# Graph attention layer with linear attention and routed experts: a new order at the seam of query stage, edge mask and first attention

**Trace summary.** One profiled execution on the slowest core, in us unless ns is written; L12 is line 12 of the kernel. 1 busy time (PEld: TensorE's weight loads), 2 busy tenths in 40 slices (PEclk: granted clock), 3 DMA queues, 4 the chain that ended last, 5 costly groups with the idle time before them and its releaser, 6 DMA issues.

```text
span 1646.6 us, 21916 instructions
## 1 busy us (share of the span) xinstructions
PE 1540.9 (94%) x8496; PEld 1024.6 (62%) x8497; DVE 818.1 (50%) x1541; ACT 322.0 (20%) x481; POOL 252.6 (15%) x236
## 2 busy tenths in 40 slices
PE   3999999999898999999989999999999999999994
PEld 3566666557777899999877555444444444444441
DVE  7765347998875799994897433111111111111111
ACT  2111112001223145570273210100000100000000
POOL 1087820000000000000000027111111111111111
PEclk9999999999999999999999999999999999999997
DMA  8900020000003533323111317925628211614315
GB/s 224 380 2 2 2 61 1 1 1 2 1 1 102 148 101 132 88 55 69 46 46 58 144 36 172 336 69 188 221 62 306 95 49 48 215 42 160 98 30 187
DMA packets 84441, 163.79 MB, mean 99 GB/s; under 512 B 18746, under 2 KB 47152, under 8 KB 84105
## 3 DMA queue, kind: packets, MB, share of 16 engines
q1 hardware_dynamic: 65975, 119.07, 22.2%
q0 software_dynamic: 12128, 23.27, 6.1%
q10 hardware_dynamic: 6258, 20.40, 4.4%
HBM read 127.75 MB, written 37.56 MB: 100 GB/s over the span
## 4 chain that ended last, share of the span: by engine, by line
PE 70%; DVE 11%; DMA 8%; issue 4%; SPq 3%; POOL 1%; DVEq 1%; ACT 1%; ACTq 0%; POOLq 0%
PE bank L787 28%; PE bank L1589 5%; PE bank L1550 5%; PE bank L1365 5%; PE bank L1375 5%; PE bank L1457 5%; PE bank L1512 3%; PE bank L697 2%; SPq L368 2%; DVE arena L2249 2%; PE bank L1393 2%; DVE arena L2218 2%; DMA arena<-out_dram,arena 2%; PE bank L1637 1%; DMA arena<-in_x_dram 1%
## 5 line engine op out<-in xcount | busy, mean ns | idle before, releaser
L787 PE MATMUL bank<-arena 128*64 128x384 f32 x3312 | 539.4, 487 | 0.6 <-ACT arena L855 0.6
L787 PEld LDWEIGHTS bank<-arena 128*64 128x64 f32 x3312 | 237.1, 137 | 291.0 <-issue 290.1
L1130 DVE SCALAR_TENSOR_TENSOR arena<-bank,arena 64x384 f32<-64x384 f32 x92 | 52.6, 611 | 379.8 <-DMA arena<-out_dram,arena 232.9
L1589 PE MATMUL bank<-arena 125*125 125x198 f32 (+1 forms) x1200 | 188.8, 316 | 11.5 <-DVE arena L2218 11.4
L1589 PEld LDWEIGHTS bank<-arena 125*125 125x125 f32 x1200 | 181.8, 191 | 16.4 <-DVE arena L2218 16.2
L1550 PE MATMUL bank<-arena 128*125 128x192 f32 x960 | 163.0, 327 | 10.4 <-DVE arena L2171 8.7
L1550 PEld LDWEIGHTS bank<-arena 128*125 128x125 f32 x960 | 155.9, 188 | 12.4 <-DVE arena L2171 10.2
L1260 POOL DMA_INDIRECT slot_table<-arena x80 | 110.4, 1380 | 105.1 <-DMA expert_in<-arena 75.7
L2055 DVE TENSOR_TENSOR arena<-arena,bank 125x417 f32 x186 | 109.4, 588 | 27.5 <-PE bank L1393 19.0
L2249 DVE SCALAR_TENSOR_TENSOR arena<-arena 125x1250 f32<-125x1250 f32 x60 | 90.9, 1516 | 11.6 <-ACT arena L1797 11.6
L654 POOL MEMSET arena<- 1x2500 f32 x1 | 2.2, 2179 | 603.4 <-DVE arena L2201 603.4
(11 more groups left out here) (296 smaller groups left out, 1511.2 us busy)
## 6 DMA issues: line engine op xcount, KB each, us to landing
arena<-in_L_ffn_w_gate_dram SPq DMA_DIRECT2D x9, 2304.0 KB, 9.1
arena<-in_L_ffn_w_up_dram SPq DMA_DIRECT2D x9, 2304.0 KB, 10.5
arena<-in_L_ffn_w_down_dram SPq DMA_DIRECT2D x9, 2304.0 KB, 8.9
arena<-score_rows ACTq DMA_DIRECT2D x18, 585.9 KB
expert_in<-arena SPq DMA_DIRECT2D x23, 384.0 KB, 12.5
arena<-expert_in ACTq DMA_DIRECT2D x23, 384.0 KB, 3.3
arena<-in_L_mix_w_qkv_dram SPq DMA_DIRECT2D x3, 2304.0 KB, 24.1
xn_columns<-arena SPq DMA_DIRECT2D x1, 3750.0 KB, 14.1
```

Of the source, the lines that this page charges most:

```text
L787: ins = tp.matmul(ps[bank][HP * h:HP * h + HP, 0:384], frm[:, b, k, HP * h:HP * h + HP], ew[h][i][:, k, n * 384:(n + 1) * 384], start=(k = ...
L1589: ins = tp.matmul(ps[bank][0:T, c * width:(c + 1) * width], ptile[0:T, j % NPT, dt * T:(dt + 1) * T], values(n - first, st), start=(st == ...
```

**Timings so far.**

| what | value |
|---|---|
| median of 3 runs | 1655.09 us (1655.03 to 1657.01) |
| the profiled execution | 1648.37 us, span 1646.6 us |
| busy time | PE 1540.9 us (94%), PEld 1024.6 (62%), DVE 818.1 (50%), ACT 322.0 (20%), POOL 252.6 (15%) |
| chain that ended last, by engine | PE 70%, DVE 11%, DMA 8%, issue 4%, SPq 3% |
| chain that ended last, L1550 and L1589 | 5% each |
| side units, L1550 | 960 matmuls, 163.0 us busy |
| mask and first attention | about 504 us to 582 us after the span's start |

**Task.**

```python
xn = layernorm(x)
# two-layer graph attention over the edges and self loops, 4 heads of 192, then 2 heads of 96
h = (xg @ W).reshape(n, H, C)
e = leaky_relu(s_src[src] + s_dst[dst], 0.2)
ee = exp(e - segment_max(e, dst)[dst])
out = segment_sum(ee / segment_sum(ee, dst)[dst] * h[src], dst)
gnn = concat([xg, out2]) @ Wu + bu
# linear attention of 12 heads
q = elu(q) + 1; k = elu(k) + 1
kv = einsum('hsd,hse->hde', k, v); z = 1 / einsum('hsd,hd->hs', q, k.sum(-2))
mix = (einsum('hsd,hde->hse', q, kv) * z) @ w_proj + b_proj
x = x + gnn + mix
x = x + experts(layernorm(x))   # 8 experts, two for each row, and one shared expert
```

**Change tried.** Both last attends (tiles 8 and 9) are issued one after the other, the second into banks 6 and 7, which the edge counts used; the two turns follow. ScalarE makes the first cast of the counts ahead of the last two copies, the second cast ahead of the transfers of the score rows, and the others behind them. TensorE's wait for the whole mask moves from all that follows to the first side unit in bank 5, and the rotation of the side units' banks is shifted by two, so that it begins with bank 7. VectorE takes five side units, not four, between the six maxima that run ahead, two, not one, after the first maximum of the first step, and two, not four, after the first `weigh`. The maximum for a later head that stood in the first step moves to a later step, in both layers.

```diff
@@ -494,8 +494,8 @@
         AHEAD = 6
 
         def maxima(n, st):
-            return ((1, 1, 1, 1, 2, 1, 1, 2, 1, 1), (1, 1, 1, 1, 1, 0, 1, 0, 0, 0), (1, 2, 1, 1, 1, 0, 0, 0, 0, 0),
-                    (0,) * 10, (1, 1, 1, 1, 0, 0, 0, 0, 0, 0), (0,) * 10)[n][st]
+            return ((0, 1, 2, 1, 2, 1, 1, 2, 1, 1), (1, 1, 1, 1, 1, 0, 1, 0, 0, 0), (1, 2, 1, 1, 1, 0, 0, 0, 0, 0),
+                    (0,) * 10, (0, 1, 1, 1, 1, 0, 0, 0, 0, 0), (0,) * 10)[n][st]
 
         def rows_place(n):
 
@@ -513,9 +513,13 @@
         CHUNKS = [1, 2, 3, 0, 0, 1, 2, 3]
         NB = NF
 
+        def mix_bank(t):
+
+            return 6 if t == NT - 1 else 2
+
         def side_bank(u):
             n = sum(side_mask(st) for st in range(NT))
-            return 6 + u % 2 if u < n else 5 + (u - n) % 3
+            return 6 + u % 2 if u < n else 5 + (u - n + 2) % 3
 
         assert sum(side_mask(s) for s in range(NT)) + sum(SIDE_START1) + sum(SIDE_START2) + SIDE_END + sum(
             side_layer1(h, s) for h in range(H1) for s in range(NT)) + sum(side_layer2(h, s) for h in range(H2) for s in range(NT)) == 2 * NF
@@ -1467,12 +1471,14 @@
 
             def attend(t):
                 pe.wait_ge(s_qfeat, KD * (t // 2 + 1))
-                if t:
+                if t == NT - 1:
+                    pe.wait_ge(s_acc, NCH)
+                elif t:
                     pe.wait_ge(s_mixn, 2 * t)
                 else:
                     pe.wait_ge(s_kvx, 1)
                 for pr in range(KD):
-                    ins = tp.matmul(ps[2 + pr // 3][0:T, (pr % 3) * 130:(pr % 3) * 130 + 130],
+                    ins = tp.matmul(ps[mix_bank(t) + pr // 3][0:T, (pr % 3) * 130:(pr % 3) * 130 + 130],
                                     qphi[:, (t // 2) % 2, pr, (t % 2) * T:(t % 2 + 1) * T], kvx[:, pr, :], start=True, stop=True)
                 ins.then_inc(s_mixps, 1)
 
@@ -1526,6 +1532,7 @@
             count_edges(NCH)
             for t in range(NT - 2, NT):
                 attend(t)
+            for t in range(NT - 2, NT):
                 turn_mix(t)
 
 
@@ -1543,6 +1550,8 @@
                     before = [w for w in range(u) if side_bank(w) == side_bank(u)]
                     if before:
                         pe.wait_ge(s_fe, before[-1] + 1)
+                    elif side_bank(u) == 5:
+                        pe.wait_ge(s_mask, 3 * NT)
                     if side_bank(u) == 5:
                         pe.wait_ge(s_row, turned[0])
                     frm = mixT if u < NF else xnT2
@@ -1565,7 +1574,6 @@
                                        tbuf[0:T, st % 2, dt * T:(dt + 1) * T], ident[0:T, 0:T])
                 ins.then_inc(s_mskT, 1)
                 side_units(side_mask(st))
-            pe.wait_ge(s_mask, 3 * NT)
 
 
             def heads(H, first, width, values, at, sides, start_units):
@@ -1769,22 +1777,25 @@
                     sc.activation(qrelu[:, q % 2], ps[q % 2][:, 0:QN], ACT.Relu).then_inc(s_qexp, 1)
                     if g and mb % 3 == 2:
                         take_mixT(2 * (g - 1) + mb // 3)
+
+            def count_floats(st):
+                if st >= 2:
+                    act.wait_ge(s_mskT, st - 1)
+                sc.activation(tbuf[0:T, st % 2], counts[0:T, st, 0:N], ACT.Copy).then_inc(s_cf, 1)
+
+            act.wait_ge(s_acc, NCH)
+            act.wait_ge(s_diagc, NT)
+            act.wait_ge(s_qps, KD * NG)
+            count_floats(0)
             take_mixT(NT - 2)
             take_mixT(NT - 1)
-            act.wait_ge(s_qps, KD * NG)
+            count_floats(1)
             act.wait_ge(s_mixps, NT)
             act.wait_ge(s_spill, 16)
             score_row(0)
             score_row(1)
-
-
-            act.wait_ge(s_acc, NCH)
-            act.wait_ge(s_diagc, NT)
-            act.wait_ge(s_qps, KD * NG)
-            for st in range(NT):
-                if st >= 2:
-                    act.wait_ge(s_mskT, st - 1)
-                sc.activation(tbuf[0:T, st % 2], counts[0:T, st, 0:N], ACT.Copy).then_inc(s_cf, 1)
+            for st in range(2, NT):
+                count_floats(st)
 
 
             def lower(n, st):
@@ -2119,7 +2130,7 @@
                     dve.wait_ge(s_mixps, t + 1)
                     if t >= 2:
                         dve.wait_ge(s_mixTp, 2 * (t - 1))
-                acc = ps[2 + b][0:T, 0:390].rearrange("p (k n) -> p k n", k=3)
+                acc = ps[mix_bank(t) + b][0:T, 0:390].rearrange("p (k n) -> p k n", k=3)
                 step(dv.reciprocal(rden[0:T, 3 * b:3 * b + 3], acc[:, :, P:P + 2]))
                 step.wait()
                 dv.tensor_tensor(mixrow[0:T, t % 2, b * 384:(b + 1) * 384].rearrange("p (k d c) -> p k d c", k=3, d=2),
@@ -2237,7 +2248,7 @@
                 take_sides(start_units[2] - (NT - 2))
                 for i in range(AHEAD):
                     largest_next(1)
-                    if i >= AHEAD - 4:
+                    if i:
                         take_sides(1)
                 for n in range(first, first + H):
                     ssrc = score(n - first)[0]
@@ -2253,9 +2264,9 @@
                         elif n > first:
                             weigh(n - 1, NT - 1)
                         if j == first * NT:
-                            take_sides(1)
+                            take_sides(2)
                         if j == first * NT + 1:
-                            take_sides(start_units[3] - 5)
+                            take_sides(start_units[3] - AHEAD - 1)
                         if n > first:
                             rows_out(n - 1, st)
                         largest_next(maxima(n, st))
```

**Outcome.** About level: a run takes 0.26% less time than it did.

The changed kernel took 1651.48 us (median of 7 runs, 1649.51 to 1653.75), the kernel before 1656.07 us beside it (7 runs, 1653.93 to 1657.68). The ratio is 0.9974, 95% interval 0.9963 to 0.9985: 4.6 us faster. 7.7 us had been forecast. Single executions of one kernel spread over some us (35 of the kernel before on one chip: 1648.5 to 1657.8 us), so one trace is read here stage by stage and not by its span: the traced execution of the changed kernel took 1650.03 us (span 1648.0 us), that of the kernel before, an uncommonly short one, 1648.37 us.

What follows compares the result with a forecast made beforehand. TensorE was taken as the limit, busy 57.18 of 57.9 us in the first attention. The terms 3.7 + 1.2 + 1.7 - 0.4 + 1.5 gave 7.7 us gained, so 1647.4 us, between 1643 and 1652.

Steps and rivals of the forecast that it cites:

- Seam: Where the query stage ends and the mask is made: 3.7 us of waits, 1.2 clock, 1.7 mask wait, less 0.4 for bank 5.
- 3.7 us of waits at the two turns and the first transposes of the mask: On TensorE, second attend fills the first wait and first cast comes earlier: of 6.28 us some 3.7 go.
- 1.2 us of clock: Mask stage, granted clock 0.94 over 28.5 us, 1.7 us lost: with shorter waits ahead, 1.2 us come back.
- the wait for the whole mask: TensorE's wait of 1.68 us behind the mask goes, as the next side unit has a free bank; counted as 1.7.
- 0.4 us at the row transpose: Cost of the new rotation, which puts the unit just ahead of the row transpose into bank 5: about 0.4 us.
- The three waits: TensorE's waits of 1.58, 1.58 and 3.12 us: twice for normalised rows, then for the first cast; 0.6 and 0.7 should stay.
- a fourth: Wait ahead of the third tile's transposes, whose cast now stands behind the transfer issues: some 1.3 us.
- First attention: Takes moved ahead of the first weighings wait there for row loads, held by transfers and not VectorE: zero gain.
- Layer two: No row ring there: of VectorE's wait of 1.78 us, 1.5 us should go.
- The strongest way to the other side: First attention: moved takes wait for the row ring, holding VectorE 10 us or more, about 1659 us; chance of slower 0.04.

**Why the prediction had the right sign and too large a gain.**

**The main cause.** The kernel became faster since TensorE waits far less at the seam, where the query stage ends and the edge mask is made, and no longer behind the mask: from the last query matmuls to the row transpose of the first head it takes 60.39 us and not 67.43. With these parts alone the kernel took 1648.85 us against 1653.44 (0.9974, interval 0.9963 to 0.9986); with the new order of takes and maxima alone 1654.92 us (1.0007, 0.9993 to 1.0020). The whole change measured 1651.48 us against 1656.07, 0.9974 (0.9963 to 0.9985), and, taken again, 0.9991 (0.9976 to 1.0006). The gain forecast for layer two did not come on top: what the new order of VectorE's takes saved TensorE in waits there, the same matmuls cost again at a lower granted clock.

**Seam: right, a little low.** The prediction counted 3.7 us of waits at the two turns and the first transposes of the mask, 1.2 us of clock, 1.7 us for the wait for the whole mask, less 0.4 us at the row transpose: 6.2 us. It was 7.04 us. The three waits fell from 6.28 us to 1.60; a fourth, ahead of the third tile's transposes, is 0.68 us where 1.3 had been expected. The clock of the mask stage rose from 0.94 to 1.00, with the first 20 transposes in 2.42 us and not 4.00. The mask wait went, and the row transpose waits 0.54 us for its bank. Which of these parts would do without the others was not run.

**First attention: near enough.** Zero was counted, as VectorE's takes of side units, moved ahead, wait there for row loads. They wait 3.68 and 1.55 us, while the row broadcasts run. The Trainium skill, "DMA: Bandwidth & Descriptors", section "Issuing engines are not separate DMA queues", says that transfers issued by different engines run on the same 16 DMA engines and interleave. The trace agrees: while ScalarE's broadcasts of 1.8 MB are under way, the DMA share is 0.92 (553 to 560 us), and a store of 94 KB issued by SyncE takes 10.1 us. SyncE issues the next row load only when such a store has landed and freed its buffer, and it waited up to 4.0 us for that. The kernel before has the same, a store of 9.2 us and a wait of 6.9 us on SyncE, but its VectorE comes for these rows later. The stretch from the first head's row transpose to layer two took 209.37 us in one trace of the changed kernel and 207.06 in the other, which had no stretch at half clock there, against 208.08; with the new order of takes alone, at the old rotation, it took 206.02.

**Layer two: the step that failed.** The prediction counted a gain of 1.5 us, from a wait of VectorE for TensorE of 1.78 us, and put the clock in this layer at nothing. That wait did go, and the first weighing of the layer came 3.9 us earlier after its row transpose (17.65 us against 21.51). But from the row transpose of layer two's scores to the output projection the kernel takes 126.34 us (128.24 in the other trace) against 124.44: a loss of 1.9 us or more where 1.5 were to be won. Up to the row transpose of the layer's first head 1.6 us (3.1) are lost: TensorE waits 1.3 us (1.2) longer, and in the other trace its clock falls to 0.95 besides. Behind that transpose TensorE idles 1.7 us (1.2) less, about as forecast, but is busy 2.0 us (1.9) longer with the same matmuls, at a granted clock of 0.93 against 0.96. I had read the order of VectorE and not what else its table sets: the moved maximum also decides in which step TensorE turns the last head's rows. The transpose moved behind the matmuls of the fifth step, to 831.98 us, where it was at 831.58, although the layer ran 5.7 us ahead by then. With the transpose alone put back a step it came at 825.49 us, TensorE idled as long (12.0 us against 11.8 and 11.3) in shorter pieces, the clock was 0.98, and the layer's second part took 90.69 us in place of 93.5 to 93.9. A second kernel with the transpose put back took 90.70 us. How much of these 3 us shows in the time is open: the kernel with the transpose put back took 1649.13 us, 0.9975 of before.

**Left out: the rotation's later price.** The side units' banks were rotated anew, and one wait of 0.4 us for a bank was counted. There are three of 0.54 us ahead of row transposes, one of them at the seam, and one of 0.88 us behind one. With the old rotation the seam took 1.3 us longer and the kernel took 1650.94 us (0.9987, 0.9977 to 0.9997), so in the time the rotation made no difference that the runs can tell.

**Left out: stretches at half clock.** In one trace of the changed kernel the first weighing (5.29 us in place of 3.62) and 96 side matmuls (17.55 in place of 15.87) ran partly at 1.2 GHz, at 1.7 us each (granted clock 0.94 from 554 to 582 us and 0.96 from 760 to 800); in a second trace of the same kernel both ran at 2.4 GHz (1.00) behind waits of the same order (1.99 and 2.40 us against 2.40 and 2.27). The Trainium skill, "TensorE: Matmul & The Clock Gate", section "What's actually happening", says that the clock has two states, half and full, and that the array's recent activity decides between them. The rows agree in that each of these stretches at half clock stands behind a wait of TensorE; they show besides that a wait of 2 us does not always bring one. Over all runs the mean granted clock was 0.9861 (7 runs) and 0.9857 (12 runs) in the changed kernel, and 0.9879 in the kernel before beside the second; 0.0022 of 1650 us is 3.6 us, an estimate from these figures and of the size of the missing gain. All kernels with the moved transpose lie at 0.9857 to 0.9874, all others at 0.9878 to 0.9897 (single executions between 0.983 and 0.993). The prediction gave the 1.2 us of clock at the seam to the sum and did not ask what a new order of waits could cost.

**The strongest way to the other side** was that takes held by row loads would cost 10 us or more in the first attention. They held VectorE for 5.2 us in one trace (3.68 and 1.55) and 4.5 us in the other (2.91 and 1.57), against 2.3 us before. Yet the stretch was no longer than before where no stretch at half clock fell into it, 207.06 us against 208.08, and 1.3 us longer where one did.

**What stays open.** The two traces of the changed kernel reach the output projection 2.0 and 6.2 us ahead of before; the medians of the times say 4.6 and, taken again, 0.6 us. From the output projection to the end it is 760.1 us in the trace before, 762.7 and 766.5 us after: weight loads waited for (none before, 1.85 us in one, 4.1 us in the other), and a stretch at half clock. These waits do not hang on the lead: with the new order of takes alone, 0.3 us ahead of before at the output projection, TensorE waited 1.85 us for them too, and with the old rotation, as far ahead as the second trace of the changed kernel, 1.80 us. The expert stage does not swallow what happens ahead of it as a rule, as 7.7 us of added work cost about 7 us. Which part of the difference between these two is the chip and which is chance was not tried, and why the clock falls in one execution and not in another is not shown.

**What to carry to other kernels.**

When an operation is moved in one engine's order, look up what else its position decides: here one table placed VectorE's maxima and also the step at which TensorE and ScalarE turn and send the next head's rows, and a lead of 5.7 us shrank to 1.1 at that head's first weighing. Follow the lead of a change from stage to stage in the trace, between the same two groups on the limiting engine; a difference of two spans mixes it with chance of the same size. Waits taken out of the seam came through whole to its end (7.04 us, the same to 0.01 us in five traces of kernels with it), but what is won there can be lost later. Beside TensorE's waits, count its granted clock: with the same idle time of 12 us in one part of layer two it was 0.93 with single waits of up to 4.1 us and 0.98 with waits of at most 2.44 us, and the difference was 3 us.

**What was not expected of the hardware.**

A wait of TensorE of 2.00 us was followed by a stretch at half clock in one execution (20 matmuls in 5.29 us), one of 1.99 us by none in another (3.62 us). A store of 94 KB took 10.1 us while broadcasts of 586 KB each were under way, and the row load behind it held VectorE for 1.55 us. The first tile of the expert stage waited 1.85 us for weights in one execution of the changed kernel and 4.1 us in another.
